# Reordered heads of two MoE feed-forward phases around an attention phase

### What is the reference?

```python
x = x + 0.5 * ffn(layernorm(x), router_w, router_bias, Wu, Wg, Wd, Su, Sg, Sd)
x = x + attn(layernorm(x), ...)      # 16 heads, semantic and RoPE scores mixed, causal
x = x + 0.5 * ffn(layernorm(x), ...)

def ffn(x, ...):
    logits = x @ router_w.T
    scores = softmax(logits)
    top = top_k(logits + router_bias, 2)
    w = scores[top] / scores[top].sum()           # combine weights
    h_e = silu(x @ Wu[e]) * (x @ Wg[e])           # for each expert e
    return sum_e w_e * (h_e @ Wd[e]) + shared(x)
```

### Which lines change?

The opening fillers go from 20 to 14, and one group of three fillers behind them, with its wait for `veps_ready`, goes. On DVE, `sources` is written ahead of `passed`, and the combine weights and the attention gates move from the place ahead of the block loop into its turns 3, 5, 7, 9 and 11. On PE, six block registers are loaded first, `project_down(1)` runs ahead of the first `tokens_in`, and the other 25 registers are loaded by fives in turns 0 to 4 of the loop. At the end of attention, the low part of the last O operand is made ahead of the scaling, and the last O products go ahead of the four turns.

```diff
-BUSY_HEAD, BUSY_STATS, BUSY_ROUTE, BUSY_TAIL, BUSY_HALF = 20, 3, 7, 5, 12
+BUSY_HEAD, BUSY_STATS, BUSY_ROUTE, BUSY_TAIL, BUSY_HALF = 14, 3, 7, 5, 12
+FIRST_REGS, MORE_REGS = 6, 5
...
             product(0)
+            dve.wait_ge(inverse_ready, 1)
+            dve.tensor_copy(sources[:], inverse[:, 0:NB]).then_inc(sources_ready, 1)
             step(dve.tensor_tensor(passed[:], ends[0:1, 1:NE + 1].unsqueeze(1).broadcast_to([1, NB, NE]),
                                    block_iota[0:1, :].unsqueeze(2).broadcast_to([1, NB, NE]), ALU.is_le))
-            dve.wait_ge(inverse_ready, 1)
-            dve.tensor_copy(sources[:], inverse[:, 0:NB]).then_inc(sources_ready, 1)
             rest(0)
...
             add_shared(0)
-            dve.wait_ge(exp_ready, 1)
-            for k in range(TOPK):
-                last = dve.tensor_tensor(placed[:, k, :, :], pick[:, k, :, :], prob[:], ALU.mult)
-            step(last)
-            step(dve.tensor_reduce(picked[:], placed[:], X, ALU.add))
-            step(dve.tensor_tensor(ksum[:], picked[:, 0, :], picked[:, 1, :], ALU.add))
-            step(dve.reciprocal(ksum[:], ksum[:]))
-            for k in range(TOPK):
-                last = dve.scalar_tensor_tensor(cw[:, k, :], picked[:, k, :], 0.5, ksum[:], ALU.mult, ALU.mult)
-            step(last)
-            if start is not None:
-                start.gates(dve)
...
                 if 0 <= i - 1 and (i - 1) % 2 == 1:
                     result_out(i - 1)
+                if i == 3:
+                    dve.wait_ge(exp_ready, 1)
+                    for k in range(TOPK):
+                        last = dve.tensor_tensor(placed[:, k, :, :], pick[:, k, :, :], prob[:], ALU.mult)
+                    step(last)
+                if i == 5:
+                    step(dve.tensor_reduce(picked[:], placed[:], X, ALU.add))
+                if i == 7:
+                    step(dve.tensor_tensor(ksum[:], picked[:, 0, :], picked[:, 1, :], ALU.add))
+                    step(dve.reciprocal(ksum[:], ksum[:]))
+                if i == 9:
+                    for k in range(TOPK):
+                        last = dve.scalar_tensor_tensor(cw[:, k, :], picked[:, k, :], 0.5, ksum[:], ALU.mult, ALU.mult)
+                    step(last)
+                if i == 11 and start is not None:
+                    start.gates(dve)
...
                 pe.wait_ge(norm.stats_done, NT)
                 keep_busy(7, BUSY_STATS)
-                pe.wait_ge(norm.veps_ready, 1)
-                keep_busy(7, BUSY_STATS)
...
             w_regs = [pe.alloc_register(f"{name}_w_at{j}") for j in range(NB)]
-            pe.load(w_regs, w_at[0:1, 0:NB])
-            w_of = [pe.snap(r, min_val=0, max_val=(NE - 1) * WCOLS) for r in w_regs]
+            pe.load(w_regs[0:FIRST_REGS], w_at[0:1, 0:FIRST_REGS])
+            w_of = [pe.snap(r, min_val=0, max_val=(NE - 1) * WCOLS) for r in w_regs[0:FIRST_REGS]]
+            project_down(1)
             pe.wait_ge(prod_done, 2)
+
+            def more_registers():
+                lo = len(w_of)
+                hi = min(lo + MORE_REGS, NB)
+                pe.load(w_regs[lo:hi], w_at[0:1, lo:hi])
+                w_of.extend(pe.snap(r, min_val=0, max_val=(NE - 1) * WCOLS) for r in w_regs[lo:hi])
...
             for i in range(-2, NB + 1):
                 if i + 2 < NB:
                     tokens_in(i + 2)
-                if i == -2:
-                    project_down(1)
                 if 0 <= i + 1 < NB:
                     up_gate_block(i + 1)
+                if i >= 0 and len(w_of) < NB:
+                    more_registers()
...
             after.half_variance(dve, 0)
+            dve.wait_ge(ot_hi, 4 * GROUPS)
+            dve.tensor_tensor(ot[:, LO, :], S[:, 0, :], ot[:, HI, :].bitcast(F32), ALU.subtract)\
+               .then_inc(m_read, 1)
             for half in range(2):
                 dve.wait_ge(geo_moved[half], MOVES * GROUPS)
             after.half_scaled(dve, 0)
-            dve.wait_ge(ot_hi, 4 * GROUPS)
-            dve.tensor_tensor(ot[:, LO, :], S[:, 0, :], ot[:, HI, :].bitcast(F32), ALU.subtract)\
-               .then_inc(m_read, 1)
...
             pe.wait_ge(exp_done, 2 * NT * GROUPS)
+            for c in range(2):
+                project_out(1, c, n + 2, (END_BANK + 1 + c) % 2, (False, n + c))
             for t in range(4):
                 after.turn(pe, t)
-            for c in range(2):
-                project_out(1, c, n + 2, (END_BANK + 1 + c) % 2, (False, n + c))
```

### What does the profiler show before the change?

One profiled execution on the slowest core, in us unless ns is written; L12 is line 12 of the kernel. 1 busy time (PEld: TensorE's weight loads), 2 busy tenths in 40 slices (PEclk: granted clock), 3 DMA queues, 4 the chain that ended last, 5 costly groups with the idle time before them and its releaser, 6 DMA issues. The chain is left out here.

```text
span 732.9 us, 11791 instructions
## 1 busy us (share of the span) xinstructions
PE 661.1 (90%) x3882; PEld 564.6 (77%) x3882; DVE 482.9 (66%) x1289; ACT 394.7 (54%) x884; POOL 290.7 (40%) x259
## 2 busy tenths in 40 slices
PE   9789967799899999989989999998998998969990
PEld 5578844578788889879879888987987987768870
DVE  6644457746857757776785775776778677854444
ACT  4444423565747647566674774765657554345430
POOL 1265264474334325436434432443643000066325
PEclk9799997899999999999999999999999999989995
DMA  8856541233303033031230312303113000856724
GB/s 310 330 140 148 110 145 36 57 87 72 71 32 72 8 94 72 1 101 23 52 101 1 73 28 73 73 1 101 42 33 72 1 1 30 317 178 174 132 94 143
DMA packets 36747, 66.50 MB, mean 91 GB/s; under 512 B 5904, under 2 KB 17040, under 8 KB 36560
## 3 DMA queue, kind: packets, MB, share of 16 engines
q1 hardware_dynamic: 32176, 53.42, 24.8%
q0 software_dynamic: 4512, 12.33, 8.2%
HBM read 37.68 MB, written 11.27 MB: 67 GB/s over the span
## 5 line engine op out<-in xcount | busy, mean ns | idle before, releaser
L1392 ACT ACTIVATE at_probs<-at_S,at_low 128x128 f32<-128x128 f32 (+7 forms) x128 | 95.2, 744 | 43.4 <-DVE at_low L1523 43.2
L1534 DVE TENSOR_TENSOR at_pt<-at_TR,at_pt 128x512 fp32r<-128x512 f32 (+1 forms) x192 | 100.5, 551 | 21.7 <-ACT at_pt L1401 19.3
L1523 DVE CUSTOM_DVE_ANT_0 at_S<-at_S,st_mask 128x128 f32<-128x128 f32 (+7 forms) x128 | 96.3, 752 | 5.3 <-PE at_S L1635 5.0
L1401 ACT ACTIVATE at_pt<-at_TR 128x512 fp32r<-128x512 f32 (+1 forms) x192 | 86.9, 489 | 23.6 <-PE at_TR L1666 23.0
L1666 PE MATMUL at_TR<-all_consts,at_probs 128*128 128x128 f32 x576 | 84.4, 274 | 13.4 <-DVE at_pt L1534 8.5
L585 POOL DMA_INDIRECT f_rows<-xn_dram,f_sources x62 | 59.4, 958 | 74.0 <-DVE f_sources L797 44.2
L1666 PEld LDWEIGHTS at_TR<-all_consts,at_probs 128*128 128x128 f32 x576 | 66.7, 140 | 22.5 <-issue 16.7
L211 POOL TENSOR_TENSOR st_rot<-st_rot,st_cs 128x512 f32<-128x512 f32 x15 | 19.3, 1286 | 158.8 <-ACT st_x L1415 149.2
L1633 PE MATMUL at_S<-all_qk 128*128 128x512 f32 (+1 forms) x192 | 72.7, 379 | 2.7 <-issue 1.5
L1351 POOL TENSOR_TENSOR st_rot<-st_rot 128x512 f32<-128x512 f32 x28 | 35.5, 1289 | 80.2 <-ACT st_rot L1434 80.2
L1635 PE MATMUL at_S<-all_qk 128*128 128x512 f32 (+1 forms) x192 | 67.1, 349 | 0.0
(11 more groups left out here) (233 smaller groups left out, 1738.3 us busy)
## 6 DMA issues: line engine op xcount, KB each, us to landing
all_qk<-st_rot SPq DMA_DIRECT2D x120, 128.0 KB, 2.4
un_w_routed<-in_w_ffn SPq DMA_DIRECT2D x16, 768.0 KB, 11.2
y_dram<-f_rows SPq DMA_DIRECT2D x30, 256.0 KB, 2.5
st_raw_qk<-in_w_qk SPq DMA_DIRECT2D x9, 512.0 KB, 3.6
st_raw_vo<-in_w_v SPq DMA_DIRECT2D x8, 256.0 KB, 3.0
st_raw_vo<-in_w_o SPq DMA_DIRECT2D x8, 256.0 KB, 3.0
f_w_raw<-in_w_ffn SPq DMA_DIRECT2D x4, 384.0 KB, 4.5
xn_dram<-f_rows SPq DMA_DIRECT2D x3, 512.0 KB, 7.8
```

What stands on the lines that cost most here:

```text
L1392: act.activation(probs_of(i, n), scores_of(i, n), ACT.Exp, bias=low[:, i % 4:i % 4 + 1], scale=-1.0, accum_out=total[:, i % 4:i % 4 + 1]). ...
L1401: act.activation(pt_cells(HI, i // QT, kt0, n, i % QT), TR[:, (BATCH[i] + c) % 2, 0:n, :], ACT.Copy)\
L1523: dve.tensor_tensor_reduce(scores_of(i, n), scores_of(i, n), mask[:, N - n:N], 1.0, 3.0e38, ALU.add, ALU.min, low[:, i % 4:i % 4 + 1]).the ...
L1534: dve.tensor_tensor(pt_cells(LO, i // QT, kt0, n, i % QT), TR[:, (BATCH[i] + c) % 2, 0:n, :], pt_cells(HI, i // QT, kt0, n, i % QT).bitcas ...
```

### How long did it take before?

| | before |
|---|---|
| median of 3 runs | 735.81 us (734.73 to 736.84) |
| profiled execution, own time | 734.61 us |
| its span | 732.9 us |
| mean granted PE clock, share of full | 0.961 |
| PE busy | 661.1 us (90%) |
| DVE busy | 482.9 us (66%) |
| ACT busy | 394.7 us (54%) |
| POOL busy | 290.7 us (40%) |

### Did it help?

Run time stayed within half a per cent, down by 0.4%.

| | before | after |
|---|---|---|
| median of 21 runs each | 736.40 us | 733.90 us |
| profiled execution, own time | 734.61 us | 735.14 us |
| its span | 732.9 us | 733.4 us |
| mean granted PE clock | 0.961 | 0.959 |

The ratio is 0.996 (95% interval 0.9945 to 0.9974), about 2.9 us less (the medians differ by 2.5), against 5.2 us forecast. The two profiled executions lie on the wrong sides of their medians, so spans can't be compared; stages can. First the timeline of the kernel after, rows that answer to the earlier trace rows and, last; columns as there.

The account below looks back on a forecast made before the run. DVE and one gather were taken to pace each FFN's head, PE the block loop. The terms, 4.2 + 3.5 + 0.1 - 2.4 - 0.2 = 5.2 us, took 735.8 to 730.6 us, range 727.6 to 733.6.

Parts of the forecast that it names:

- Register loads: Block loop, PE's queue: 25 loads cost at most 0.095 us each, up to 2.4 us an FFN; 1.2 taken.
- Start of the loop, 4.2 and 3.5 us: Block 0's hidden turn: 4.2 us sooner in the first FFN, opening included; 3.5 us in the second, without it.
- ScalarE's first copy: First FFN's block start: becomes the limit once the down product fills the wait, at 35.9 us, before at 36.02.
- The 1.94 us: Ahead of block 0's hidden turn, first FFN: PE's wait for DVE, still at the combine weights.
- The down product in the wait: Block start: the down product, before run after PE's 3.34 us wait for the first gathered rows, now fills it.
- The wait for gathered rows: Block start: PE stood 3.34 us for the first gathered rows; the second FFN shows the same wait, 2.93 us.
- Routing order: Head: `passed` behind `sources` starts the gather about 0.45 us sooner, delays weight addresses and exponential by some 0.3 us.
- Opening, 0.8 us: First FFN's opening: with 14 fillers and one group of three fewer, PE can follow DVE; 0.8 us gained.
- O products, 0.1 us: End of attention: the moved O products bring about 0.1 us, since DVE's work there only changes order.
- The strongest way to the other side: Loads at full 2.4 us an FFN and PE's clock falling after the shorter opening eat the gain; ends at 737.

### Why the forecast had the right sign and was too large

The main cause: the change moves the block loops forward, and its own register loads in the loop take most of that back. In the changed kernel's trace block 0's hidden turn (PE's turn of its hidden values) came 2.99 us sooner in the first FFN and 3.58 in the second, both counted from the rank products (PE's counts of tokens by expert, in the middle of the head), and the first five turns of the loop then lost 2.27 and 2.35 us, 4.6 together. With the 25 loads left out the kernel took 0.9919 of the time before (0.9893 to 0.9944), and with the same registers loaded one a turn 0.9919 (0.9903 to 0.9936), against 0.996 (0.9945 to 0.9974) for the change. So loading by fives costs about 3.0 us of time (0.0041 of 736 us; 1.4 to 4.6 by the last two intervals, combined as independent).

Step by step:

- *Register loads: the term that was mis-sized.* The forecast took 0.095 us a register as a bound, 2.4 us an FFN, and then took half of it, 1.2 us, without a reason given. The bound was nearly paid in full: 2.27 and 2.35 us. And the cost isn't per register: loaded one a turn, the same 25 registers lost nothing. Five loaded at once held PE's sequencer for 1.23 to 1.45 us in eight of ten loads, and their turns took 1.98 to 2.52 us for 1.63; the two loads of five that took only 0.60 us left turns of 1.74 us, and one register took 0.30 us. In these traces a load that ended before PE had worked off what was queued was nearly free, and a longer one was not. With 4.6 us given back in place of 2.4 the forecast's sum would be 3.0, beside 2.9 measured; that it comes so close is partly luck, since terms below fell short too and 1.00 us came from a stage that nobody forecast.
- *Start of the loop, 4.2 and 3.5 us.* The sum came out right; which part of the change earned it did not (next two points). Without the opening's 0.8 us the forecast for the first FFN was 3.4, and 2.99 came. In the second, 3.58 came for 3.5. ScalarE's first copy did become the limit in the first FFN: PE waited 1.67 us for it. It stood behind a table load of 1.28 us from 36.09 us, which no run moved; in the second FFN the wait was 0.45 us.
- *Credit within that sum.* The 1.94 us for which PE waited on VectorE's combine work were counted to its move. With the combine work put back ahead of the loop the first hidden turn came later by 0.01 and 0.38 us only: the earlier down product had brought the shared add forward, and the combine work was over at about the time when the first silu was there. That is counted from the block's up product; counted from the rank products it came 0.02 us sooner and 1.06 later. The ratio was 0.9983 (0.9966 to 0.9999), 1.7 us slower than the changed kernel (0.1 to 3.3), so by the time some credit may remain.
- *The down product in the wait.* The forecast let it fill PE's wait. With it put back behind the first turn of rows the ratio was 0.9996 (0.9982 to 1.001), 2.6 us slower than the changed kernel (1.2 to 4.1). In the trace of that kernel, counted from the rank products, the first hidden turn came only 0.51 us later in the first FFN and 0.16 sooner in the second. Time and trace disagree, so how the gain at the loop's start divides between this move, the combine work's and the split register load stays open.
- *The wait for gathered rows.* Before, the trace named a DMA as what ended PE's waits of 3.34 and 2.93 us ahead of the first turn of rows. In the same waits PE's sequencer loaded 31 registers, for 2.80 and 2.62 us, and worked on them until 34.4 and 648.9 us; the rows had landed at 34.4 and 648.5, and the turn came at 34.62 and 649.12. So the load lay almost wholly under the wait for the rows, and in the second FFN it ended last, by some 0.4 us, and not the DMA named. The end of the register work and the first gather (issued at 644.3 us) there:

```profile
L981 PEldq MOVE  x1: 29/29/29, 648.9 to 648.9; - x1
...
DMA to landing us min/median/max: 4.2/4.2/4.2
```

- *Routing order.* `sources` came 6.97 us behind the rank products for 7.46: 0.49 us won, 0.45 forecast. `w_at` came 0.20 us later, 0.3 forecast.
- *Opening, 0.8 us.* Shown in part in the stage, not in the time. The transposes started at 9.71 us for the end of the fillers at 10.51, but PE then had to follow VectorE until 12.31 us. The first router product started at 11.94 to 12.57 us in six traces with 14 fillers, at 12.65 and 12.67 in two with 20. With the old opening put back the ratio was 0.9977 (0.9959 to 0.9996), not told apart from the change.
- *O products, 0.1 us.* From the root that ends the variance to the start of the second FFN it took 6.01 us after and 5.61 before: 0.4 us longer, and the same 6.0 us in all seven traces with the moved products. The turns now come last, and ScalarE's copies of them, at 621.55 us for 1.08 us, ended the phase:

```profile
616.89 0.21 ACT L151 ACTIVATE st_std<-st_veps 128x4 f32<-128x4 f32 x1 [2.27 <-DVE st_veps L146]
...
621.55 1.08 ACT L197 ACTIVATE all_xh<-at_S 128x512 fp32r<-128x512 f32 x2 [3.41 <-PE at_S L190]
...
622.90 0.21 POOL L574 MEMSET f_ones<- 128x128 bf16 x1 [41.08 <-POOLq L1204]
```

The strongest way to the other side was loads at their full price and a clock that falls sooner. The full price came true, and in the profiled execution the clock fell sooner too, though not shown to be by the opening; the kernel was still faster, since the gain at the loops' start was larger than the loads' cost.

What stays open: the stages of the two profiled executions, after less before, are -0.35 us to the first router product, +1.61 and +1.60 from there (in the second FFN from its start) to the rank products, -2.99 and -3.58 to block 0's hidden turn, +2.27 and +2.35 in the first five turns, -1.00 from the first loop's last block to the root of the variance at the end of attention, +0.39 from there to the second FFN and +0.23 behind the last loop: 0.5 us more in all. Without the 3.2 us ahead of the rank products, which go with the place of the low clock, 2.7 us less is left; that is an estimate, near the 2.5 to 2.9 us of the times. Where the 1.00 us comes from isn't shown. The clock also blurs the price of the loads: the kernel with single loads was traced twice, and its first block took 4.00 us from up product to hidden turn in one trace, with PE at half clock, and 2.05 in the other. So that is a matter of the execution and not of the kernel.

### What carries over to other kernels?

A register load runs in the engine's own sequencer, ahead of everything behind it: split it so that each piece is shorter than the work already queued, one register a turn here, rather than a few large pieces. When a wait's named releaser is a DMA, look up when that DMA landed and what the sequencer itself did in that time. And when two moves clear the same wait, undo them one at a time before crediting either.

### What did the runs show of the hardware?

A load of registers from SBUF on PE took 0.30 us for one, 0.93 us for six ahead of the loop, 1.24 us for five in the loop and 2.71 us for 31 (medians). In each of the four traces with loads of five, the one of registers 16 to 20 took 0.60 us and the others 1.23 to 1.45; why isn't shown. The Trainium skill, page "DMA: Bandwidth & Descriptors", section "Latency and other measured facts", gives about 600 ns as the floor of a `tensor_load`, without naming engine or memory; the 50 loads of one register here, at 295 to 343 ns, are below it, and the measurement decides.

PE's granted clock stood at 0.50 in the router and shared up products of every first FFN traced here, but from about 14.9 us in one run and 17 us in another, and in the second FFN not in every run, with the same opening. In two executions of the kernel with single loads, instruction for instruction the same, the way from the second FFN's start to the operation behind the rank products took 12.88 and 14.47 us. The Trainium skill, page "TensorE: Matmul & The Clock Gate", Part 1, says that the gate's activity window is "free-running — it doesn't reset when your kernel starts"; those two executions agree with that. So one pair of traces can't weigh a gain of this size.
